# Rows of an adjacency matrix by one-hot products, with the convolution of earlier rows woven in: how the operations are cut and where they land

### Which function is being tuned?

```python
def _gcn_conv(x, W, b, src, dst, norm, num_nodes):     # 3125 nodes, 50000 edges, self loops added
    h = x @ W                                          # W: 256 x 128
    msgs = h[src] * norm[:, None]                      # norm = deg^-1/2[src] * deg^-1/2[dst]
    out = jax.ops.segment_sum(msgs, dst, num_segments=num_nodes)
    return out + b

h = relu(_gcn_conv(x, W1, b1, ...))
out = _gcn_conv(h, W2, b2, ...)
```

### What was edited?

Both one-hots of a window now lie side by side (the last index of `hots` and of a new tile `places` says which), and one VectorE operation writes both for a group of 6, 6, 6 or 7 windows. ScalarE copies two banks at a time: four copies in a turn, of 8, 8, 6 and 3 windows, and the windows go round three pairs of banks. High and low features are multiplied in one product of 256 columns, 25 of them in a turn, into one of two banks that alternate; VectorE adds the two halves in two operations, one after the second group of one-hots and one after the third, where one operation stood after the third. The loop has six turns in its body in place of four, and more turns are written out behind it.

```diff
@@ -42,10 +42,10 @@
 SW_SCALE = 16384.0
 SPARE = 256.0
 CH = [4, 4, 4, 4, 3, 3, 3]
-WP = WB + 1
-PAIRS_OF = [3, 3, 3, 4]
-PAIR0 = [0, 3, 6, 9]
-GROUPS = len(PAIRS_OF)
+COPIES = [(0, 2), (2, 2), (4, 2), (6, 1)]
+WINDOWS_OF = [6, 6, 6, 7]
+WINDOW0 = [0, 6, 12, 18]
+GROUPS = len(WINDOWS_OF)
 CHUNK = 4
 NC = (NB + CHUNK - 1) // CHUNK
 REGION = CHUNK * N // 2
...
@@ -122,11 +122,9 @@
         s.h1 = s.h1_flat[:, :].rearrange("p (b c) -> p b c", b=NB)
         s.h2 = sb("h2_parts", [BL, NB, 2 * HID], F16)
-        s.aggT_all = sb("agg_rows", [128, WP * BL])
-        s.aggT = s.aggT_all[:, 0:N]
+        s.aggT = sb("agg_rows", [128, N])
         s.dinvN = sb("dinv_cols", [BL, NB])
-        s.keyT = sb("keyT", [128, NB, WP], F16)
-        s.loT = sb("loT", [128, NB, WP], F16)
+        s.places = sb("places", [128, NB, WB, 2], F16)
         s.flag = sb("covered", [128, 1], I32)
         s.ident = sb("ident", [128, 128])
         s.ones = sb("ones", [128, 128])
...
@@ -382,7 +380,7 @@
     ROW, TOP, DEG = 128, 256, 400
     CHECKED = NB + 5
     FIRST_HOTS = (20, 21, 23, 24)
-    s.hots = s.aggT_all[:, :].bitcast(F16).rearrange("p (k g c w) -> p k g c w", k=2, g=WP // 2, w=2)
+    s.hots = s.aggT[:, :].bitcast(F16).rearrange("p (n c k) -> p n c k", n=WB, k=2)
     SPLIT_AT = 18
     LAST = NB + 7
...
@@ -586,13 +582,10 @@
         def first_hots(g):
-            p0, np = PAIR0[g], PAIRS_OF[g]
-            iota = s.iotaW[:, :, :].unsqueeze(1).to_broadcast([128, np, BL, 2])
-            for k, m in ((0, s.loT), (1, s.keyT)):
-                places = m[:, 0, 2 * p0:2 * (p0 + np)].rearrange("p (g w) -> p g w", w=2)
-                ins = dve.tensor_tensor(s.hots[:, k, p0:p0 + np], iota,
-                                        places.unsqueeze(2).to_broadcast([128, np, BL, 2]), ALU.is_equal)
-            ins.then_inc(s.hot, 1)
+            w0, n = WINDOW0[g], WINDOWS_OF[g]
+            dve.tensor_tensor(s.hots[:, w0:w0 + n], s.iotaW[:, :, :].unsqueeze(1).to_broadcast([128, n, BL, 2]),
+                              s.places[:, 0, w0:w0 + n, :].unsqueeze(2).to_broadcast([128, n, BL, 2]),
+                              ALU.is_equal).then_inc(s.hot, 1)
         def first_counts(qs):
             for q in qs:
...
@@ -769,12 +761,12 @@
             pair = EW[:, q, :].rearrange("p (e k) -> p e k", k=2)
             act.activation(src[:, q * SLOTS:(q + 1) * SLOTS], pair[:, :, 0], ACT.Copy).then_inc(src_r, 1)
-        def spread_out(m, tail, n):
+        def spread_out(k, tail, n):
             act.wait_ge(turned, n)
-            act.activation(m[:, 0:20, 0:WB], bank(s, BIG, 128, 0, 500).rearrange("p (t w) -> p t w", w=WB), ACT.Copy).then_inc(spread_e, 1)
-            act.activation(m[:, 20:NB, 0:WB], bank(s, SMALL, 128, tail, BL).rearrange("p (t w) -> p t w", w=WB), ACT.Copy).then_inc(spread_e, 1)
+            act.activation(s.places[:, 0:20, :, k], bank(s, BIG, 128, 0, 500).rearrange("p (t w) -> p t w", w=WB), ACT.Copy).then_inc(spread_e, 1)
+            act.activation(s.places[:, 20:NB, :, k], bank(s, SMALL, 128, tail, BL).rearrange("p (t w) -> p t w", w=WB), ACT.Copy).then_inc(spread_e, 1)
         act.wait_ge(ident_r, 1)
         act.activation(s.ident16[:, :], s.ident[:, :], ACT.Copy).then_inc(spread, 1)
...
@@ -1055,13 +1047,20 @@
     iota = s.iotaW[:, :, :].unsqueeze(1)
     z = s.yz[:, 0, :].rearrange("p (a n) -> p a n", n=HID)
     used, copied, conv = sem("used"), sem("copied"), sem("conv")
-    biased, scaled, hi_r, lo_r = sem("biased"), sem("scaled"), sem("hi"), sem("lo")
+    halved, biased, scaled, hi_r, lo_r = (sem(x) for x in ("halved", "biased", "scaled", "hi", "lo"))
     looped = sem("looped")
-    NCH = len(CH)
+    NCH, NCOPY = len(CH), len(COPIES)
     START = [sum(CH[:c]) for c in range(NCH)]
-    CONV = 7
+    CONV = [6, 7]
     fold = Fold(nc, s, "bc_")
     dinv_out = sem("dinvout")
+    def place(phase, q):
+        return (phase + q) % 3 * 2
+    def product(odd):
+        return bank(s, CONV[odd], BL, 0, 2 * HID)
     def sync(sp):
         sp.wait_ge(s.columns_in, 2)
...
@@ -1074,12 +1073,13 @@
         turn(0, 0, build=True, first=True)
         turn(1, 1, build=True, loops=True)
-        turn(2, 0, build=True, loops=True, convolve=True)
-        turn(3, 1, build=True, loops=True, convolve=True, scale=True)
-        with eng.Fori(1, NB // 4) as r:
-            for k in range(4):
-                turn(4 * r + k, k % 2, build=True, loops=True, convolve=True, scale=True, split=True)
-        turn(NB - 1, 0, build=True, loops=True, convolve=True, scale=True, split=True)
+        turn(2, 2, build=True, loops=True, convolve=True)
+        turn(3, 3, build=True, loops=True, convolve=True, scale=True)
+        with eng.Fori(0, 3) as r:
+            for k in range(4, 10):
+                turn(6 * r + k, k % 6, build=True, loops=True, convolve=True, scale=True, split=True)
+        for t in range(22, NB):
+            turn(t, t % 6, build=True, loops=True, convolve=True, scale=True, split=True)
         turn(NB, 1, loops=True, convolve=True, scale=True, split=True)
         turn(NB + 1, 0, convolve=True, scale=True, split=True)
         turn(NB + 2, 1, scale=True, split=True)
...
@@ -1087,32 +1087,37 @@
     def vector(dve):
         start_at(dve, [used], WB)
-        start_at(dve, [biased], 1)
-        def turn(t, odd, build=False, first=False, loops=False, convolve=False, scale=False, split=False):
+        start_at(dve, [biased], 2)
+        def turn(t, phase, build=False, first=False, loops=False, convolve=False, scale=False, split=False):
+            odd = phase % 2
             for g in range(GROUPS):
                 if build and not first:
-                    p0, np = PAIR0[g], PAIRS_OF[g]
-                    dve.wait_ge(used, t * WB + min(2 * (p0 + np), WB))
-                    for k, m in ((0, s.loT), (1, s.keyT)):
-                        places = blk(m[:, :, 2 * p0:2 * (p0 + np)], t).rearrange("p (g w) -> p g w", w=2)
-                        ins = dve.tensor_tensor(hots[:, k, p0:p0 + np], iota.to_broadcast([128, np, BL, 2]),
-                                                places.unsqueeze(2).to_broadcast([128, np, BL, 2]), ALU.is_equal)
-                    ins.then_inc(hot, 1)
-                if scale and g == 2:
+                    w0, n = WINDOW0[g], WINDOWS_OF[g]
+                    dve.wait_ge(used, t * WB + w0 + n)
+                    places = s.places[:, bass.ds(t, 1), w0:w0 + n, :].rearrange("p a n k -> p (a n) k")
+                    dve.tensor_tensor(hots[:, w0:w0 + n], iota.to_broadcast([128, n, BL, 2]),
+                                      places.unsqueeze(2).to_broadcast([128, n, BL, 2]), ALU.is_equal).then_inc(hot, 1)
+                if scale and g == 1:
                     dve.wait_ge(lo_r, t - 2)
                     dve.wait_ge(conv, t - 2)
-                    dve.scalar_tensor_tensor(z[:, 1 - odd], bank(s, CONV, BL, 0, HID), s.dinvN[:, bass.ds(t - 3, 1)],
-                                             s.sb1[:, :], ALU.mult, ALU.add).then_inc(biased, 1)
+                    dve.scalar_tensor_tensor(z[:, 1 - odd], product(1 - odd)[:, 0:HID], s.dinvN[:, bass.ds(t - 3, 1)],
+                                             s.sb1[:, :], ALU.mult, ALU.add).then_inc(halved, 1)
+                if scale and g == 2:
+                    dve.wait_ge(halved, t - 2)
+                    dve.scalar_tensor_tensor(z[:, 1 - odd], product(1 - odd)[:, HID:2 * HID], s.dinvN[:, bass.ds(t - 3, 1)],
+                                             z[:, 1 - odd], ALU.mult, ALU.add).then_inc(biased, 1)
         turns(dve, turn)
     def gpsimd(pool):
         start_at(pool, [lo_r], 2)
-        def turn(t, odd, build=False, first=False, loops=False, convolve=False, scale=False, split=False):
+        def turn(t, phase, build=False, first=False, loops=False, convolve=False, scale=False, split=False):
+            odd = phase % 2
             if split:
                 pool.wait_ge(hi_r, t - 3)
...
@@ -1129,27 +1134,32 @@
         pool.wait_ge(lo_r, NB + 2)
     def scalar(act):
-        start_at(act, [copied], NCH)
+        start_at(act, [copied], 3)
         fold.take_sums(act)
-        def turn(t, odd, build=False, first=False, loops=False, convolve=False, scale=False, split=False):
+        def turn(t, phase, build=False, first=False, loops=False, convolve=False, scale=False, split=False):
+            odd = phase % 2
             if build and convolve and not scale:
                 fold.take_m(act)
-            for c in range(NCH):
-                if first and c == 3:
+            for q, (c, b) in enumerate(COPIES):
+                if first and q == 1:
                     fold.take_kx(act)
                 if build:
-                    act.wait_ge(used, t * WB + START[c] + CH[c] + WB)
-                    src = bank(s, c, BL, 0, CH[c] * BL).rearrange("p (n w h) -> p h n w", n=CH[c], w=W)
+                    n = CH[c]
+                    act.wait_ge(used, t * WB + START[c] + b * n + WB)
```

(51 more changed lines are left out.)

### Where does the old version spend its time?

One profiled execution on the slowest core, in us unless ns is written; L12 is line 12 of the kernel. 1 busy time (PEld: TensorE's weight loads), 2 busy tenths in 40 slices (PEclk: granted clock), 3 DMA queues, 4 the chain that ended last, 5 costly groups with the idle time before them and its releaser, 6 DMA issues. The chain is left out here.

```text
span 517.1 us, 11819 instructions
## 1 busy us (share of the span) xinstructions
PE 467.1 (90%) x3948; PEld 342.9 (66%) x3948; DVE 358.2 (69%) x715; ACT 245.6 (47%) x523; POOL 238.7 (46%) x317
## 2 busy tenths in 40 slices
PE   3678999998999999999789899999999987697995
PEld 2235576666999999999735456665556655455995
DVE  4554767955688888888103888888888899956332
ACT  3324746654687887888401244444344444454000
POOL 3787868641132313223103367676776666730000
PEclk9969999996799999999989999999999999889999
DMA  4535321102000000000042111104111110000232
GB/s 134 158 67 105 118 70 42 40 31 3 1 2 3 0 0 0 0 0 1 3 147 69 40 41 41 35 27 129 41 41 30 31 51 0 2 1 1 68 97 85
DMA packets 25989, 22.68 MB, mean 44 GB/s; under 512 B 6862, under 2 KB 25083, under 8 KB 25820
## 3 DMA queue, kind: packets, MB, share of 16 engines
q1 hardware_dynamic: 21738, 17.98, 12.7%
q10 hardware_dynamic: 3250, 3.20, 2.0%
q0 software_dynamic: 960, 0.96, 1.0%
HBM read 15.71 MB, written 6.41 MB: 43 GB/s over the span
## 5 line engine op out<-in xcount | busy, mean ns | idle before, releaser
L1146 ACT ACTIVATE adj<-PS 125x500 f32 (+3 forms) x175 | 91.1, 563 | 23.7 <-PE PS L1175 20.8
L1187 PE MATMUL PS<-h_parts,adj 125*125 125x128 f16 x1250 | 94.3, 223 | 1.4 <-DVE yz L1107 1.2
L1591 PE MATMUL PS<-adj,h_parts 125*128 125x500 f16 (+1 forms) x350 | 82.9, 358 | 4.7 <-PEq L156 4.7
L1187 PEld LDWEIGHTS PS<-h_parts,adj 125*125 (+1 forms) x1250 | 83.5, 137 | 3.8 <-issue 1.7
L1175 PE MATMUL PS<-agg_rows 128*125 128x125 f16 x625 | 61.6, 233 | 1.6 <-ACT adj L1146 1.1
L1100 DVE TENSOR_TENSOR agg_rows<-iotaW,loT 128x750 f16<-128x750 f16 x96 | 55.5, 578 | 8.3 <-PE PS L1175 8.2
L875 PE MATMUL PS<-adj 128*125 128x512 f32 x100 | 55.2, 678 | 3.5 <-ACT adj L747 2.9
L1119 POOL TENSOR_TENSOR h_parts<-yz,h_parts 125x128 f32 (+1 forms) x25 | 22.1, 884 | 77.5 <-ACT h_parts L1154 77.5
L1591 PEld LDWEIGHTS PS<-adj,h_parts 125*128 125x128 f16 x350 | 32.5, 98 | 36.5 <-issue 6.9
L476 POOL TENSOR_TENSOR adj<-adj,minus_half 125x9 f32<-125x9 f32 (+2 forms) x30 | 47.6, 1585 | 15.7 <-DVE adj L572 12.0
L1100 DVE TENSOR_TENSOR agg_rows<-iotaW,keyT 128x750 f16<-128x750 f16 x96 | 54.8, 571 | 0.0
(11 more groups left out here) (223 smaller groups left out, 814.9 us busy)
## 6 DMA issues: line engine op xcount, KB each, us to landing
adj<-in_x SPq DMA_DIRECT2D x50, 125.0 KB
xnT_spill<-adj SPq DMA_DIRECT2D x25, 125.0 KB, 2.4
out<-adj ACTq DMA_DIRECT2D x25, 125.0 KB
agg_rows<-dinv_spill SPq DMA_DIRECT2D x1, 1562.5 KB, 6.4
keyT<-xnT_spill SPq DMA_DIRECT2D x9, 125.0 KB, 2.1
loT<-xnT_spill SPq DMA_DIRECT2D x8, 125.0 KB, 2.1
adj<-xnT_spill SPq DMA_DIRECT2D x8, 125.0 KB, 2.0
adj<-in_wkvT SPq DMA_DIRECT2D x1, 512.0 KB, 5.6
```

The lines of the kernel that those rows point to most:

```text
L1146: act.activation(dst, src, ACT.Copy).then_inc(copied, 1)
L1187: mm = pe.matmul(dst, s.adj[0:BL, bass.ds((t - 2) * N + h * BL, BL)], s.h1[:, h, p * HID:(p + 1) * HID], start=(h == 0 and p == 0), stop=( ...
L1591: mm = pe.matmul(bank(s, CV[c % 2], 128, 0, n * BL), s.h2[:, h, p * HID:(p + 1) * HID], adj[:, c * CHUNK:c * CHUNK + n, h, :], start=(x == ...
```

### What were the times without the change?

| what | before |
|---|---|
| time, median of 3 runs | 515.74 us |
| the profiled execution: its own time | 519.2 us |
| the profiled execution: its span | 517.1 us |
| TensorE busy | 467.1 us (90%) |
| VectorE busy | 358.2 us (69%) |
| ScalarE busy | 245.6 us (47%) |
| 1250 convolution products (L1187) | 94.3 us busy |
| 625 window products (L1175) | 61.6 us busy |
| 192 one-hot operations (L1100) | 55.5 + 54.8 us busy |
| 175 copies of a bank (L1146) | 91.1 us busy, mean 563 ns |

### What happened to the run time?

The edit cost 1.8% of the run time.

The changed kernel took 525.16 us (median of 4 runs, 524.19 to 530.87) against 515.86 us for the kernel before: a ratio of 1.0179, 95% interval 1.013 to 1.0227. Timed again beside fresh runs of the kernel before, it took 525.27 us against 516.38 us, a ratio of 1.0178 (1.0156 to 1.0201). It is slower by 9 us. Some executions of a kernel get a lower granted clock and take over 1.5% longer; the ratios leave these out, the medians do not.

The account below looks back on a forecast made before the run. A ring through VectorE was to hold the 22 full turns at 5.0 us, gaining about nothing; the ends gave 1.8 and 0.8 us less 0.3 for a second bias: -2.3 us, so 513.4 us, range 507.5 to 517.5.

Parts of the forecast that it names:

- the ring: In a full turn, VectorE waits for the last convolution product, then biases and builds groups TensorE needs that turn: 5.0 us.
- TensorE's saving: Wide products in a full turn: 25 of 256 columns take about 2.8 us, fifty of 128 columns 3.1 to 3.7.
- 4.5 us a turn without waits: TensorE's own work in a full turn, put at about 4.5 us after the change, against 4.92 us before.
- a shorter ring: Alternative for the full turns: if the ring is shorter than thought, TensorE's 4.5 us bounds, near 506 us; no chance given.
- 1.8 less 0.3: At the end: two turns that only convolve gain 1.8 us together; a second bias at the end adds 0.3.
- the ring's length: Full turn: 0.34 product seen, 0.27 bias, 0.85 group, 0.27 bias, 1.15 group, 2.1 TensorE: 5.0 us, as before.
- "-2 to +2 us" for 22 turns: The 22 full turns together bring about nothing, -2 to +2 us, as the ring takes back what TensorE saves.
- the 0.8 us to be won in the first turns: At the start: the first turns and the first one-hots lose about 0.8 us of time.
- the way to the slower end: Full turns: long one-hots or their signals cost 0.25 us a turn more than reckoned, no slack: 519 us; slower 0.16.

Follow-up runs that it names:

- changed, second bias behind: The changed kernel with only VectorE's second bias operation moved, from behind the third group of one-hots to behind the fourth: median 522.71 us, ratio 1.0003 to the kernel before.

### Why was the prediction wrong?

It said 513.4 us (507.5 to 517.5) and faster; the kernel took 525.2 us and was slower.

**The main cause of the measured outcome** is the order of VectorE's operations: the bias that waits for the last convolution product stands ahead of the third group of one-hots in place of behind it. That one move, made alone in the kernel before, took 525.31 us (ratio 1.0177, 1.0155 to 1.0199), as much as the whole change (525.27 us, 1.0178, on the same chip). With both bias operations of the changed kernel moved one place later it took 507.14 us, a ratio of 0.9725 (0.9634 to 0.9817). So what the rest of the change saves is real, and the order hides it and costs time on top.

**Right: which work bounds the turn.** The prediction named the ring, last product, bias, third group, second bias, fourth group, TensorE to the end, said that it would take back TensorE's saving, and that ScalarE's copies stay off the path. The trace of the changed kernel shows the two engines waiting for each other in every turn and no wait for a copy.

**Right: the work saved.** The long one-hots cost what was reckoned: all of them 92.3 us in place of 110.3, and three in a row 2.75 us (from 194.51), against 0.98 + 0.85 + 0.85 us and the last one's end. TensorE was put at 4.5 us a turn without waits, a little too long: with the biases moved, turns took 4.28 us. The time given for a shorter ring, near 506 us, does not follow from that term: 4.92 less 4.5 us over 22 turns is 9 us, and so near 504 us.

**Right: the way into the next stage.** From the bias of turn 25 on, the two turns that only convolve and the way to the next stage gave 1.5 us (10.42 us against 11.94), as the forecast 1.8 less 0.3.

**Wrong: the ring's length, 5.0 us "as before", and "-2 to +2 us" for 22 turns.** It took 5.26 us, against 4.95 before: 6.6 us over 21 turns of the traces. Term by term, a usual turn of the loop had 0.38 us until the product is seen (put at 0.34), 0.27 bias (0.27), 1.08 third group (0.85), 0.26 second bias (0.27), 1.11 fourth group up to the load of the 19th window (1.15), and 2.21 us of TensorE (2.1): 5.31 us. The term that was too small is above all the third group, and two things were left out of the sum:
- GpSimd. The third group was put at 0.85 us from start to start. It took 1.11 us in the turn from 192.50 us (193.14 to 194.25), because GpSimd's 0.40 us addition to the diagonal begins just before it. Without that addition it took 0.84 us (190.58 to 191.42), and the turn fell by 0.18 us. The prediction had no row of GpSimd in its sum. The Trainium skill, in "SBUF — State Buffer", section "Who interferes with whom", says that a VectorE instruction with two SBUF inputs contends with a GpSimd instruction that reads SBUF, and that the one issued first has the shared pair of ports. By that page the third group, which has two such inputs, had to be delayed once it started behind the addition; the trace agrees, with 1.17 us against 0.93.
- The loop. Addresses that depend on the loop were not thought of. With all turns written out, a turn took 5.01 us; most of the loop's turns take 0.3 us more. Before, TensorE was always behind with its own work, and what VectorE lost on the way was lost in its idle time; in a ring it adds up.

The two are not independent, as 0.10 us of the loop's 0.3 us comes through the third group. Turns with neither, the written-out ones of the kernel without the addition, took 4.88 us. So the rest of the sum, 5.0 us, was 0.1 us too long.

**Wrong: the 0.8 us to be won in the first turns.** From the first window product to the bias of turn 4 the repeat of the changed kernel took 24.20 us against 24.27 before: nothing was won there. Ahead of the first window product the two traces of the changed kernel are 1.6 us ahead of and 1.7 us behind the kernel before (119.29 and 122.51 against 120.86 us), so no gain of the first one-hots is to be seen either. In the first trace this stretch took 25.97 us, with a granted clock of 0.59 in place of 0.67 from 119 to 140 us. The repeat had 0.67, so that loss is of the run and not of the change.

**Luck in the rival: the way to the slower end.** The prediction said that the long one-hots or their signals might cost 0.25 us more a turn, with no slack in the ring to take it, and gave 519 us and 0.16 for slower. The size came out, 0.26 us a turn more than reckoned, and so did the lack of slack. The cause named for it did not: a long one-hot without GpSimd's addition beside it cost the 0.85 us that were reckoned.

**Not in the sum at all: the granted clock.** The turns, less the gain behind them, make the changed kernel 5 us slower, and 9 us were timed. The time of the kernel before follows the granted clock of the execution. A straight line through 26 of its timed executions, those in the ratios, falls by 3.5 us for 0.01 of clock (an estimate), from 515.44 us at 0.974 to 522.83 us at 0.955, and none lies over 2.1 us off it. Held against that line, each kernel differs from before by what its trace shows for the stage, from the first window product to the next stage's first product (140.2 us before):

| kernel | a turn, traced | stage against before, traced | time against before at the same granted clock |
|---|---|---|---|
| changed kernel, first trace and repeat | 5.26, 5.26 us | +6.8, +5.2 us | +5.4 us |
| before, the bias moved ahead alone | 5.22 us | +6.4 us | +6.5 us |
| changed, no addition to the diagonal | 5.08 us | +1.3 us | +1.6 us |
| changed, second bias behind | 5.02 us | -0.3 us | +0.2 us |
| changed, no loop | 5.01 us | -0.4 us | +0.1 us |
| changed, both biases behind | 4.28 us | -15.9 us | -16.2 us |

Seven of the changed kernel's eight executions had a mean granted clock of 0.961 to 0.963, and five of the eight executions of the kernel before beside the repeat had 0.972 to 0.974. By the line that is the other 4 us. Why these kernels were granted a lower clock there is not shown; on the chip of the other four kernels it scattered from 0.946 to 0.976, for the kernel before too.

### What carries over to other kernels?

Before an operation that waits for another engine is moved ahead in a program, follow the chain from what it waits for, through all that now stands behind it, to the moment when the other engine needs that, and on to what it waited for: if the chain closes, its length is the turn, whatever the engines' busy shares say. The slack of the kernel before was not VectorE's idle time just before the bias, which is as long in the changed kernel (0.94 us in the turn shown, 0.88 before). It was the 0.6 us by which the fourth group was done before TensorE wanted it, and one place in the order spent it. And a saving on the bounding engine should be tried with the waiting operation moved later first: here the same operations in another order are 507 or 525 us.

In a ring, count each small thing that is free elsewhere: an operation of GpSimd that starts at the wrong moment was worth 0.18 us a turn and the loop 0.25 us, and either was about as large as the bias operation that was argued about. And before a timed difference is explained to the last microsecond, hold the times against executions of the same granted clock.

### What did the runs show of the hardware?

**VectorE and GpSimd: who starts first.** In the changed kernel the third group's duration follows its overlap with the addition to the diagonal. From its timeline, five turns:

```profile
140.22 0.40 POOL L1130 TENSOR_TENSOR adj<-adj,ident 125x125 f16<-125x125 f16 x1 [7.02 <-ACT adj L1156]
...
140.53 0.93 DVE L1100 TENSOR_TENSOR agg_rows<-iotaW,places 128x1500 f16<-128x1500 f16 x1
...
145.42 0.40 POOL L1130 TENSOR_TENSOR adj<-adj,ident 125x125 f16 x1
145.53 1.08 DVE L1100 TENSOR_TENSOR agg_rows<-iotaW,places 128x1500 f16<-128x1500 f16 x1
...
166.94 0.93 DVE L1100 TENSOR_TENSOR agg_rows<-iotaW,places 128x1500 f16<-128x1500 f16 x1
167.01 1.12 POOL L1130 TENSOR_TENSOR adj<-adj,ident 125x125 f16 x1
...
198.48 0.40 POOL L1130 TENSOR_TENSOR adj<-adj,ident 125x125 f16 x1
198.50 1.17 DVE L1100 TENSOR_TENSOR agg_rows<-iotaW,places 128x1500 f16<-128x1500 f16 x1
...
245.95 0.40 POOL L1130 TENSOR_TENSOR adj<-adj,ident 125x125 f16<-125x125 f16 x1
246.09 1.05 DVE L1100 TENSOR_TENSOR agg_rows<-iotaW,places 128x1500 f16<-128x1500 f16 x1
```

Where GpSimd begins first, its 0.40 us reach 0.09, 0.29, 0.38 and 0.26 us into the group, and the group takes 0.93, 1.08, 1.17 and 1.05 us: from 0.26 us on, the overlap less 0.14 us is added to 0.93. Where VectorE begins first (166.94), the group keeps its 0.93 us and the addition takes 1.12. That turn and the next one like it lasted 5.11 and 5.14 us, against 5.30 and 5.34 us for their neighbours. With both biases moved one place later it is the same with the group of 1750 elements: GpSimd first (191.35, VectorE at 191.38), 0.40 us for the addition and 1.29 for the group; VectorE first (195.66, GpSimd at 195.72), 1.05 us for the group and 1.25 for the addition. GpSimd's subtraction in the same turn (L1119 before, L1124 after) fell from a median of 981 ns to 430 ns: in the turn shown it now starts at 192.72 us, while VectorE waits for the last product, and before it started at 193.87 us beside the one-hots.

**The loop.** From 182 to 235 us, turns in the loop's body took 5.30 to 5.37 us in the changed kernel, and the same turns written out 5.0 us. In the loop a register instruction of 53 to 57 ns stands ahead of VectorE's bias in each of the 18 turns; with all turns written out the trace has none. That these instructions are the cause was not isolated.

**The granted clock.** It is 1.00 from 145 to 229 us in the kernel before, the changed kernel, and the one with the biases moved. With the biases moved the clock's mean over the span was 0.947, against 0.961 for the changed kernel: its profiled execution, at 510.14 us the slowest of its four, had a stretch at the lower level late in the span, where the kernels do not differ. So the 4.28 us a turn are not helped by the clock, and the time of that execution is rather too long.
